# The expert biases of a second mixture of experts: from products with exact gates on TensorE to multiply-adds on VectorE

**Trace summary.** The page is one execution under the profiler, slowest core; times in us unless marked ns, Lnnn a source line. Parts: engine busy times, 40 slices in busy tenths (PEclk is TensorE's granted clock), DMA queues, the critical chain, the costliest instruction groups (busy, mean ns, idle before and its releaser), DMA issues.

```text
span 1457.8 us, 20051 instructions
## 1 busy us (share of the span) xinstructions
PE 1363.5 (94%) x7816; PEld 615.4 (42%) x7816; DVE 967.9 (66%) x1985; ACT 685.1 (47%) x856; POOL 202.2 (14%) x345
## 2 busy tenths in 40 slices
PE   6869999999999998999997899999999999899998
PEld 3423334333333244656553333333333334375565
DVE  5668889888898515454358788988888861423321
ACT  3324465666666762223132355666666676313211
POOL 2311231211211100001032104112112110100000
PEclk9978999999999998999998899999999999899999
DMA  5582105205100000100147510450440000000000
GB/s 173 150 128 51 30 5 66 34 5 75 25 5 9 9 1 4 42 1 16 50 116 135 92 33 6 50 62 5 54 58 5 8 5 4 4 4 11 15 15 15
DMA packets 40345, 57.50 MB, mean 39 GB/s; under 512 B 12608, under 2 KB 31304, under 8 KB 40136
## 3 DMA queue, kind: packets, MB, share of 16 engines
q1 hardware_dynamic: 35642, 51.62, 19.8%
q0 software_dynamic: 4608, 4.60, 1.5%
HBM read 36.92 MB, written 14.68 MB: 35 GB/s over the span
## 4 chain that ended last, share of the span: by engine, by line
PE 83%; DVE 10%; DMA 3%; ACT 2%; issue 1%; POOL 1%; SPq 0%; DVEq 0%; ACTq 0%
PE psum L839 18%; PE psum L807 16%; PE psum L823 15%; PE psum L935 9%; PE psum L913 6%; DVE mx L1086 5%; PE psum L921 5%; PE psum L765 3%; PE psum L858 2%; DMA q_stack<-area 2%; PE psum L827 2%; PE psum L811 2%; PE psum L773 2%; PE psum L871 1%; PE psum L741 1%; DVE area L1103 1%
## 5 line engine op out<-in xcount | busy, mean ns | idle before, releaser
L1086 DVE TENSOR_REDUCE mx<-psum 128x1 f32<-128x512 f32 (+3 forms) x1120 | 679.8, 666 | 78.8 <-PE psum L811 40.5
L673 ACT ACTIVATE work<-psum 128x1024 f32<-128x1024 f32 (+3 forms) x640 | 541.8, 893 | 398.3 <-PE psum L823 259.5
L807 PE MATMUL psum<-k_stack,q_stack 108*128 108x512 bf16 (+7 forms) x1280 | 391.1, 361 | 13.3 <-DVE mx L1086 11.7
L823 PE MATMUL psum<-q_stack,k_stack 99*128 99x512 bf16 (+7 forms) x1280 | 348.7, 354 | 21.1 <-DMA q_stack<-area 19.5
L839 PE MATMUL psum<-work,v_all 128*17 128x512 f32 (+3 forms) x2560 | 297.2, 537 | 6.6 <-DVE area L1103 6.1
L807 PEld LDWEIGHTS psum<-k_stack,q_stack 96*128 96x128 bf16 (+1 forms) x1280 | 115.8, 99 | 295.9 <-DVE mx L1086 234.7
L823 PEld LDWEIGHTS psum<-q_stack,k_stack 99*128 99x128 bf16 (+1 forms) x1280 | 118.6, 99 | 166.8 <-ACT work L673 60.9
L935 PE MATMUL psum<-w_mix,work 128*128 128x256 f32 x512 | 125.8, 406 | 0.9 <-DVE work L1229 0.9
L1125 DVE TENSOR_TENSOR xs<-psum,xs 128x512 f32<-128x512 f32 x32 | 22.1, 691 | 136.6 <-PE psum L935 88.3
L935 PEld LDWEIGHTS psum<-w_mix,work 128*128 128x128 f32 x512 | 102.9, 204 | 22.0 <-issue 5.8
L811 PE MATMUL psum<-tri,ident_bf 128*128 128x128 bf16 x512 | 102.3, 226 | 0.0
(11 more groups left out here) (114 smaller groups left out, 867.4 us busy)
## 6 DMA issues: line engine op xcount, KB each, us to landing
q_stack<-q_parts SPq DMA_DIRECT2D x36, 256.0 KB, 16.0
k_stack<-k_parts SPq DMA_DIRECT2D x36, 256.0 KB, 18.0
q_parts<-work SPq DMA_DIRECT2D x32, 192.0 KB, 2.7
k_parts<-work SPq DMA_DIRECT2D x32, 192.0 KB, 2.7
xT<-area POOLq DMA_DIRECT2D x32, 128.0 KB, 2.5
q_stack<-q_parts SPq DMA_DIRECT2D x48, 64.0 KB, 2.8
k_stack<-k_parts SPq DMA_DIRECT2D x48, 64.0 KB, 2.8
xs<-x SPq DMA_DIRECT2D x4, 512.0 KB, 7.4
```

The costliest lines, as they stand in the source:

```text
L673: act.activation(probs[:, (2 * k + hh) % 4, :, 0:w], psum[:, 2 * hh:2 * hh + 2, 0:w], ACT.Exp).then_inc(at_exp[l], 1)
L807: last = pe.matmul(dst, q_stack[0:KA[l], par, i // TPB, h0 + h, i % TPB * P:(i % TPB + 1) * P], k_stack[0:KA[l], par, s0 // TB, h0 + h, s0 ...
L823: last = pe.matmul(psum[:, h, 0:w], k_stack[0:KB[l], grp % 2, j // TPB, h, j % TPB * P:(j % TPB + 1) * P], q_stack[0:KB[l], grp % 2, b, h, ...
L1086: V.tensor_reduce(mx[:, h0:h0 + nh, i, s0 // TB], slot[:, 0:nh * w].rearrange("p (h c) -> p h c", h=nh), AX.X, ALU.max).then_inc(a_max[l], 1)
```

**Timings so far.**

| what | before |
| --- | --- |
| median of 3 runs | 1459.59 us (1454.97 to 1463.5) |
| the profiled execution | 1459.7 us, span 1457.8 us, mean granted clock 0.956 |
| PE, DVE, ACT, POOL busy | 1363.5 (94%), 967.9 (66%), 685.1 (47%), 202.2 us (14%) |
| chain that ended last, by engine | PE 83%, DVE 10%, DMA 3%, ACT 2% |
| granted clock, 1334 to 1346 us and 1346 to 1361 us | 0.72 and 1.00 |
| granted clock, 1385 to 1395 us and 1395 to 1410 us | 0.83 and 1.00 |
| `brow` from `rows`, a row sent to all partitions, 640 KB | 7.6 us from issue to landing |
| first product of hidden rows and gates on DVE in this mixture | starts at 1264.33 us |

**Reference program.**

```
logits = xf @ gate_w
top_logits, top_idx = jax.lax.top_k(logits, K)            # K = 2, E = 8
top_gates = jax.nn.softmax(top_logits, axis=-1)
gates = jnp.sum(jax.nn.one_hot(top_idx, E) * top_gates[..., None], axis=1)
h = gelu(jnp.einsum('nd,edh->neh', xf, w1) + b1)
out_e = jnp.einsum('neh,ehd->ned', h, w2) + b2            # b2 is (8, 256)
routed = jnp.einsum('ne,ned->nd', gates, out_e)
shared = gelu(xf @ shared_w1 + shared_b1) @ shared_w2 + shared_b2
return (routed + shared).reshape(B, S, D)                 # added to the residual x
```

**Change tried.** The product of `gTf` and `b2` in `down_pair` goes, and with it `gate_rows_exact`, the copy to `gTf` and one of the three uses of `SIDE_BANK` per block. The rows of `b2` are sent to all 128 partitions (8 KB on each) by one transfer into the space of `q_stack`, once the last attention output has been normalised. In each block VectorE adds, for each of the four groups of 128 tokens and each of the eight experts, gate times row to `xs`: one `scalar_tensor_tensor` over 128 partitions and 256 columns, 32 in a block. Those of the first two groups stand behind the product of the same expert's hidden rows; those of the last two groups stand behind the mixture and ahead of the routing of the next block. The adds of one expert wait for those of the expert before.

```diff
-        b2_s = sb("b2_s", [E1, D])
+        b2_rows = q_stack[:, 0, 0:2, :, :].rearrange("p b h t -> p (b h t)").bitcast(F32).rearrange("p (e c) -> p e c", e=E1)
-        gTf = work[0:E1, 7168:7168 + TB]
-        SIDE = (2 + M0, 3 + E1)
-        GATE_ITEMS = (2, 3)
+        SIDE = (2 + M0, 2 + E1)
+        GATE_ITEMS = (2, 2)
...
+                else:
+                    sp.wait_ge(at_yn[1], NBLK)
+                    sp.dma_start(b2_rows.rearrange("p e c -> p (e c)"), b2.broadcast_to([P, E1 * D])).then_inc(b2_in, 16)
...
-            def gate_rows_exact(b):
-
-                pe.wait_ge(side_free[1], GATE_ITEMS[1] * b + 2)
-                for q in range(TPB):
-                    last = pe.transpose(psum[0:E1, SIDE_BANK, q * P:(q + 1) * P], rt[:, 5, q, 0:E1], ident[:, :])
-                last.then_inc(side_mm[1], 1)
...
-                    if l == 1:
-                        pe.matmul(dst, gTf[:, c0:c0 + P], b2_s[:, :], start=True, stop=False)
                     for m in range(mm):
-                        last = pe.matmul(dst, hidden[:, m, c0:c0 + P], w[:, m, :], start=(m == 0 and l == 0), stop=(m == mm - 1))
+                        last = pe.matmul(dst, hidden[:, m, c0:c0 + P], w[:, m, :], start=(m == 0), stop=(m == mm - 1))
...
                     if l == 1:
                         hidden_mm(l, b, 2)
-                        gate_rows_exact(b)
...
                     if l == 1:
-                        dve.wait_ge(xb_done[2], pair // 2 + 1)
+                        dve.wait_ge(b2_add, TPB * E1 * (pair // 2 + 1))
...
+            def add_expert_bias(b, half, e):
+
+                if half == 0 and e == 0:
+                    dve.wait_ge(xb_done[2], b + 1)
+                    dve.wait_ge(b2_in, 16)
+                elif e:
+                    dve.wait_ge(b2_add, 2 * (E1 * (2 * b + half) + e))
+                for q in (2 * half, 2 * half + 1):
+                    row = xs[:, TPB * b + q, :]
+                    V.scalar_tensor_tensor(row, b2_rows[:, e, :], rt[:, 5, q, e:e + 1], row, ALU.mult, ALU.add).then_inc(b2_add, 1)
...
-                if l == 1:
-                    dve.wait_ge(side_mm[1], n0 + 2)
-                    V.tensor_copy(gTf, psum[0:E1, SIDE_BANK, :]).then_inc(side_free[1], 1)
-                first = n0 + (1 if l == 0 else 2)
+                first = n0 + 1
                 for m in range(me):
...
                     V.tensor_tensor(hidden[:, m, :], psum[:, SIDE_BANK, :], src[:, q % 2, :], ALU.mult).then_inc(hid_done[l], 1)
+                    if l == 1:
+                        add_expert_bias(b, 0, m)
+
+            def rest_of_bias(b):
+                for e in range(E1):
+                    add_expert_bias(b, 1, e)
...
+                    if l == 1:
+                        rest_of_bias(b)
                     if b + 1 < NB:
                         route(b + 1)
```

More of the change, by code:

```diff
@@ L393, in two_layers @@
         down_mm = sems("down_mm", 2)
+        b2_in = sem("b2_in")
+        b2_add = sem("b2_add")
         x_out = sem("x_out")
-        SMALL = 3
+        SMALL = 2
         MIX_DMAS = 3 * G0 + sum(I0 * g % P + I0 > P for g in range(G0))
@@ L430, in load_small @@
             def load_small():
-                sp.dma_start(b2_s[:, :], b2).then_inc(small_in, 16)
                 sp.dma_start(merge_i[:, :], merge0).then_inc(small_in, 16)
@@ L1196, in route1 @@
                 step(1, V.tensor_tensor(second, second, bc(rsmall[:, 6, :], E1), ALU.mult))
-                if b:
-                    dve.wait_ge(side_mm[1], SIDE[1] * (b - 1) + 3)
                 step(1, V.tensor_tensor(rt[:, 5, :, 0:E1], first, second, ALU.add))
                 cut_gates(1, b, rt[:, 5, :, 0:E1], E1)
+            def add_expert_bias(b, half, e):
[7 more added lines that the diff above has]
+                    V.scalar_tensor_tensor(row, b2_rows[:, e, :], rt[:, 5, q, e:e + 1], row, ALU.mult, ALU.add).then_inc(b2_add, 1)
             def mixture(l, b):
@@ L1369 @@
         ("merge0", _np.tile(a("L0_ffn_merge_groups"), 3).reshape(-1, 1)), ("dominant0", a("L0_ffn_dominant_experts")),
-        ("w1", a("L1_ffn_w1")), ("w2", a("L1_ffn_w2")), ("b2", a("L1_ffn_b2")),
+        ("w1", a("L1_ffn_w1")), ("w2", a("L1_ffn_w2")), ("b2", a("L1_ffn_b2").reshape(1, -1)),
         ("sw1", a("L1_ffn_shared_w1")), ("sw2", a("L1_ffn_shared_w2")),
```

**Estimate beforehand.** TensorE was taken to bound the second mixture; removing the product of gates and `b2` (9.9 us) and the exact gates (5.1 us) gives 15.0 us less, with added work in VectorE's idle time: 1445 us, range 1438 to 1452 us.

**Effect.** Faster: a run takes 1.6% less time than it did.

The kernel after takes 1436.07 us (median of 4 runs, 1434.14 to 1438.45); the kernel before took 1460.45 us in the same comparison (1454.97 to 1463.5). The ratio is 0.9838, with a 95% interval of 0.9804 to 0.9872: 24.4 us less, where 15 us were forecast. The measured time lies 2 us under the lower end of the range.

A forecast was written before the change was run, and what follows sets the result against it.

The forecast's parts named there:

- The exact gates: Second mixture, before the first spread: transposes, copy to `gTf` and hand-over leave the chain, 1.27 us in each of four blocks, 5.1 us.
- the price of the product: Down stages of the second mixture: the product of gates and `b2` costs 0.62 us per group, 16 groups, 9.9 us.
- the clock: Start of down stages: falls to 0.72 and 0.83 cost 1.5 to 3 us each; shifted work may meet it better or worse.
- What bounds the stage, and what leaves the chain: Second mixture: TensorE bounds it; the product of gates and `b2` and the exact gates leave the chain, together 15.0 us.
- The added work on VectorE: Behind hidden products: two multiply-adds, about 0.4 us each, make a 1.6 us step in a 2.23 us period; next product not late.
- The feared 1.0 us for a multiply-add: VectorE steps, strongest way to lose: two SBUF operands make steps 2.8 us, 0.55 us over the period in 32 steps, about 1462 us.
- The transfer of `b2`: Ahead of the second mixture: 1 MB takes 8 to 12 us, issued near 1249 us, landing before the 1264 us product or soon after.

**Why the prediction was right in sign and too small.**

**Main cause.** The change won 24.4 us (1460.45 to 1436.07 us), mostly because the product of the gates with `b2` left the down stages, in which TensorE multiplies the hidden rows by `w2`. With that product alone left out the kernel took 1442.17 us beside 1459.05 us, 16.9 us less. Of these, 12.6 us are instructions at the full clock: 0.79 us in each of 16 groups of 128 tokens, shown by down stages of 17.37 us without it and 4 x (0.62 + 4.51) = 20.5 us with it. The exact gates that left with it are 5.1 us; the rest, 6.7 us in the two traces, is TensorE's clock.

**What failed.** The forecast was 15.0 us less, 9.4 us short. Two terms of its sum failed: the price of the product, 2.7 us too low, and the clock, which it put at nothing and which gave 6.7 us in the two traces. The clock is the larger miss: with the product at its measured price the sum comes to about 1442 us, inside the range of 1438 to 1452 us; it is the clock that carries the time under it.

**What bounds the stage, and what leaves the chain: right.** TensorE bounds the second mixture, and both parts named as leaving the chain did leave it: the products, and the transposes and copies of the exact gates.

**The price of the product: mis-sized.** The forecast took the product's own row, 0.62 us per group, and got 9.9 us. It measured 0.79 us and 12.6 us. The missing 0.17 us stood in the rows beside it, twenty instructions in 4.51 us instead of 4.34 us. The cause is the change between 128 rows and 8: the weight loads stood idle for 0.33 us at either end of the product, and with a product of 128 rows in its place they ran on without a break, a group fell from 5.13 to 4.75 us and the kernel from 1459.05 to 1450.81 us. With eight rows of other data in place of the gates a group still took 5.13 us. Row counts between 8 and 128 were not tried. The Trainium skill says in "TensorEngine Tiling (Array Packing)", section Key Properties, that changing the tiling mode drains TensorE; that the 8 rows are run in another such mode is our reading, and the idle 0.33 us at both changes agree with it. The number was to be had from the profile before: its first mixture, which has no such product, ran 48 instructions in 10.44 us, 0.217 us each and not 0.226 us.

**The exact gates: right in size.** 1.27 us per block and 5.1 us in all were forecast; in the traces 1.38 + 1.27 + 1.27 + 1.21 = 5.1 us went, and the spread follows the hidden product of expert 2 at once.

**The clock: named, but put at nothing in the sum.** The forecast called the clock doubtful, named two falls in the down stages of before, and let it go either way. The trace of before had a third fall, in the first block (6.20 us for 4.51 us), and one in the first product for hidden rows behind the first spread of the gates (3.29 us for 1.91 us). It went one way: 4.7 us in the down stages of the two traces (falls to 1.2 GHz in three stages before, in one after), 1.4 us in that first hidden product, and some tenths beside them, 6.7 us in all. The medians say that this is not only a matter of the profiled executions: with the exact gates alone left out the kernel took 10.5 us less than before, where its instructions account for 5.1 us, and with the product alone left out 16.9 us less, where they account for 12.6 us. How the 6.7 us divide over the falls rests on one trace of each kernel. The sum for the two traces is 12.6 + 5.1 + 6.7 = 24.4 us; the remaining 0.9 us of the 25.4 us (with rounding) lie ahead of the mixture, in code that the change doesn't touch.

**What stays open of the clock.** In the eight traces taken, 9 of the 24 down stages that belong with logits of a next block had a fall, and none of the 8 last blocks, which have no logits to make. With the logits moved between the down pairs of the kernel before, so that dense products stood right ahead of them, it took 1455.47 us beside 1460.26 us, but two stages still fell, behind the 16 product instructions of 8 columns that make the logits. So a wait ahead is not needed for a fall; the logits always went before one. Why a stage falls in one kernel and not in another isn't shown: falls were more frequent in kernels that kept the 8-row product (6 of 9 stages) than in those without any product in its place (2 of 12), with 1 of 3 for the product of 128 rows, but these are few. The first hidden product took 3.29 to 3.71 us in all four traces with the exact gates, and 1.91 us in three of the four without. In those three TensorE stood idle for 1.25 to 1.28 us ahead of the spread; the exact gates add a wait of 0.77 us behind their transposes. In the fourth trace without them, of the kernel after without the adds, TensorE stood idle for 2.22 us there and the product took 3.52 us. So this fall goes with the longer waits, of which the exact gates are one.

**The added work on VectorE: right.** A multiply-add was priced at about 0.4 us and took 0.87 / 2 = 0.43 us; 0.75 us of most periods stayed idle. Without the adds and the transfer the kernel took 1436.01 us, with them 1436.07 us. The feared 1.0 us for a multiply-add with two operands from SBUF did not come, but for the first one in three of the four blocks, told below. The transfer of `b2` took 5.6 us, less than the 8 to 12 us allowed; issued at 1247.4 us, it landed well before the first add at 1262.68 us.

**What to carry to other kernels.**

Price an instruction on the bounding engine by the period of the run it stands in, with and without it, and not by its own row: here a small product among large ones also slowed what stood beside it, and a like run without it elsewhere in the trace gives the clean rate. A product with few rows between products of 128 rows can cost more than one of full rows (0.79 against 0.41 us here), so a term like this one, of 8 rows, is a good candidate for an engine that has idle time in each period, if the period has room for it and buffers come free as before. Where stages of a trace ran at the lower clock, count what they cost as a term with a range of its own: here the removal of small work beside them gave some of it back.

**What the runs showed of the hardware that was not expected.**

A product of 8 rows and 256 columns, two instructions, lengthened a group by 0.79 us; one of 128 rows by 4.75 - 4.34 = 0.41 us.

The first multiply-add of a block took far longer than the rest in three of the four blocks. Timelines of DVE and of POOL in the kernel after:

```profile
1262.68 1.63 DVE L1206 SCALAR_TENSOR_TENSOR xs<-q_stack,rt,xs 128x256 f32<-128x256 f32 x2
```

```profile
1261.28 2.35 POOL L556 TENSOR_TENSOR xs<-xs,brow 128x1024 f32<-128x1024 f32 x1 [10.68 <-DVE xn L1049]
```

The pair took 1.63 us instead of 0.87 us beside GpSimd's add of another block's rows, which ended at 1263.63 us; its first multiply-add took 1.24 us and ended 0.29 us after that. In the next two blocks, beside the same add of GpSimd, the first pair took 1.57 us, and in the last block, which has no such add beside it, 0.87 us. The Trainium skill says in "SBUF — State Buffer", section SBUF: two separate sides, that a VectorE operation with two SBUF inputs and a GpSimd operation that reads SBUF lock a port pair against each other for a whole instruction; these pairs agree with it. It cost nothing that shows here, as VectorE's idle time took it up.
